# Other slots for the chain from xn to Softplus, and a last store in four tiles

**Profile.** One profiled execution on the slowest core, in us unless ns is written; L12 is line 12 of the kernel. 1 busy time (PEld: TensorE's weight loads), 2 busy tenths in 40 slices (PEclk: granted clock), 3 DMA queues, 4 the chain that ended last, 5 costly groups with the idle time before them and its releaser, 6 DMA issues.

```text
span 999.2 us, 17366 instructions; the slowest of 8 cores (988.1 to 999.2 us)
## 1 busy us (share of the span) xinstructions
PE 858.7 (86%) x6236; PEld 727.6 (73%) x6236; DVE 894.3 (89%) x893; ACT 909.7 (91%) x1720; POOL 699.1 (70%) x428
## 2 busy tenths in 40 slices
PE   4778988881589988998998899889999999997997
PEld 3767777771468766876787688778968887886786
DVE  3999999998879989999798899988998899898996
ACT  2989899999699989999999899999989988999992
POOL 0003000000599998999799899989998997999996
PEclk8989999995699999999899999999888888999999
DMA  9997899980013112212312432243134123223422
GB/s 251 321 329 269 281 323 346 343 303 20 18 36 93 44 46 91 91 48 90 87 43 43 95 87 53 44 89 89 45 55 129 44 43 77 53 43 53 96 59 57
DMA packets 40682, 118.13 MB, mean 118 GB/s; under 512 B 5043, under 2 KB 5043, under 8 KB 33430
## 3 DMA queue, kind: packets, MB, share of 16 engines
q1 hardware_dynamic: 40598, 117.04, 41.0%
HBM read 108.37 MB, written 8.65 MB: 117 GB/s over the span
## 4 chain that ended last, share of the span: by engine, by line
DVE 31%; PE 26%; ACT 23%; POOL 11%; issue 6%; SPq 1%; DMA 1%; POOLq 0%; DVEq 0%; ACTq 0%
DVE bT L824 11%; PE BP L1082 10%; ACT avals L538 10%; ACT bT L532 9%; POOL h L464 9%; DVE h L878 8%; PE Y L1040 8%; DVE bT L817 2%; DVE bT L819 2%; DVE bT L818 2%; DVE xt L780 2%; PE M L953 1%; PE Y L1059 1%; PE Y L1049 1%; PE M L938 1%
## 5 line engine op out<-in xcount | busy, mean ns | idle before, releaser
L464 POOL TENSOR_TENSOR h<-h,crep 128x1024 f32<-128x1024 f32 x256 | 604.1, 2376 | 28.0 <-DVE h L878 17.3
L532 ACT ACTIVATE bT<-duT,BT 128x512 f32<-128x512 f32 x512 | 363.1, 716 | 4.6 <-PE BP L1082 4.0
L538 ACT ACTIVATE avals<-delta,Aneg 128x512 f32<-128x512 f32 x512 | 360.6, 715 | 0.1
L1082 PE MATMUL BP<-ident,bT 128*128 128x128 f32 x2048 | 335.6, 290 | 27.4 <-DVE h L878 18.6
L878 DVE TENSOR_TENSOR_SCAN h<-avals,state,BP 128x512 f32<-128x512 f32 x256 | 310.3, 1263 | 32.7 <-PE BP L1082 28.3
L878 DVE TENSOR_TENSOR_SCAN h<-avals,BP 128x512 f32<-128x512 f32 x256 | 295.7, 1204 | 41.4 <-PE BP L1082 39.7
L1040 PE MATMUL Y<-ident,h 128*128 128x128 f32 x2048 | 320.5, 282 | 10.4 <-POOL h L464 10.3
L1082 PEld LDWEIGHTS BP<-ident,bT 128*128 128x128 f32 x2048 | 244.7, 147 | 115.6 <-DVE h L878 53.1
L1040 PEld LDWEIGHTS Y<-ident,h 128*128 128x128 f32 x2048 | 250.9, 145 | 13.0 <-POOL h L464 13.0
L462 POOL COPY state<-h 128x2 f32<-128x2 f32 x128 | 24.9, 195 | 185.9 <-DVE h L878 185.6
L1019 PEld LDWEIGHTS BP<-xt 128*128 128x128 f32 x426 | 55.2, 199 | 42.0 <-ACT xt L549 41.3
(11 more groups left out here) (165 smaller groups left out, 904.8 us busy)
## 6 DMA issues: line engine op xcount, KB each, us to landing
crep<-c_rows SPq DMA_DIRECT2D x128, 256.0 KB, 3.9
h<-in_L_attn_u SPq DMA_DIRECT2D x27, 1024.0 KB, 9.3
avals<-in_L_attn_u SPq DMA_DIRECT2D x26, 1024.0 KB, 9.2
duT<-in_L_attn_u SPq DMA_DIRECT2D x9, 1024.0 KB, 9.6
xt<-in_L_attn_u SPq DMA_DIRECT2D x8, 1024.0 KB, 8.3
out<-xt SPq DMA_DIRECT2D x8, 1024.0 KB, 8.1
delta<-in_L_ffn_weight SPq DMA_DIRECT2D x1, 1024.0 KB
c_rows<-dbl SPq DMA_DIRECT2D x8, 32.0 KB, 7.9
```

Of the source, the lines that this page charges most:

```text
L464: g.tensor_tensor(hn, hn, crep[:, step % NCREP].unsqueeze(1).to_broadcast([P, NC // 2, L]), ALU.mult).then_inc(prod_done, 1)
L532: ins = a.activation(bT[:, s % NB, i], duT[:, q, i], ACT.Copy, scale=BT[:, q, i, n:n + 1])
L538: a.activation(avals[:, (K * NS + n) % NA, c], delta[:, q, c], ACT.Exp, scale=Aneg[:, c, n:n + 1]).then_inc(a_ready, 1)
L1082: last = t.transpose(BP[unit % NBP][:, j * P:(j + 1) * P], bT[:, buffer, j, c * P:(c + 1) * P], ident[:, :])
```

**Old kernel.**

| | us |
|---|---|
| time, median of 3 | 996.47 (996.1 to 999.46) |
| the profiled execution, its own time | 1001.03 |
| its span on the slowest core (core 3) | 999.2 |
| TensorE busy | 858.7 |
| VectorE busy | 894.3 |
| ScalarE busy | 909.7 |
| GpSimd busy | 699.1 |

**Computes.**

```python
xn = (x - mean(x)) / sqrt(var(x) + 1e-5)          # x: 32 x 1024 x 512, float32
# selective scan, state size 16
x_dbl = xn @ W_x.T
delta_r, Bm, Cm = split(x_dbl, [64, 80])
delta = softplus(delta_r @ W_dt.T + b_dt)
A_bar = exp(delta[..., None] * -exp(log_A))
b_el  = delta[..., None] * Bm[:, :, None, :] * xn[..., None]
h[t]  = A_bar[t] * h[t-1] + b_el[t]                # along the 1024 positions
y = einsum('bldn,bln->bld', h, Cm) + xn * D_param
# linear layer with x and weight rounded to fp8 by one scale for the whole tensor
f = fake_quant_fp8(xn) @ fake_quant_fp8(weight).T + bias
out = x + y + f
```

**Modification.** Most entries of the slot tables get other numbers. The third and fourth projections to delta go from slots 22 and 23, where ScalarE's first two Softplus stood too, to 26 and 27, with those Softplus at 24 and 25. The range of slots with two decays has seven slots instead of six, and so has the range with none. The output of the last chunk is stored in four DMAs, each when its tile of Y has been taken, with a semaphore each.

```diff
-PE_AT = {"xnT0": 0, "xnT1": 2, "xnT2": 4, "xnT3": 6, "dbl": 8, "pre0": 17, "pre1": 18, "pre2": 22, "pre3": 23,
-         "BT": 25, "turn0": 30, "turn1": 33, "turn2": 36, "turn3": 39}
-PROJECT_AT = [8, 10, 12, 14]
-D_AT = [38, 44, 49, 57]
-FFN_AT = [20, 26, 34, 35, 41, 42, 46, 47]
-
-ACT_AT = {"xnT0": 2, "xnT1": 4, "xnT2": 6, "xnT3": 8, "dbl": 16,
-          "soft0": 22, "soft1": 23, "soft2": 26, "soft3": 27,
-          "BT": 30, "norm0": 46, "norm1": 49, "norm2": 52, "norm3": 55}
-
-TWO_DECAYS = range(16, 22)
-NO_DECAY = range(22, 28)
-
-DVE_AT = {"power0": 3, "power1": 5, "power2": 7, "power3": 8, "step": 16,
-          "turn0": 33, "turn1": 36, "turn2": 39, "turn3": 42}
+PE_AT = {"xnT0": 0, "xnT1": 1, "xnT2": 5, "xnT3": 6, "dbl": 10, "pre0": 19, "pre1": 20, "pre2": 26, "pre3": 27,
+         "BT": 30, "turn0": 33, "turn1": 36, "turn2": 39, "turn3": 42}
+PROJECT_AT = [10, 12, 14, 16]
+D_AT = [41, 47, 50, 57]
+FFN_AT = [22, 24, 29, 31, 35, 38, 44, 45]
+
+ACT_AT = {"xnT0": 3, "xnT1": 4, "xnT2": 8, "xnT3": 9, "dbl": 19,
+          "soft0": 24, "soft1": 25, "soft2": 29, "soft3": 30,
+          "BT": 34, "norm0": 49, "norm1": 52, "norm2": 55, "norm3": 58}
+
+TWO_DECAYS = range(17, 24)
+NO_DECAY = range(24, 31)
+
+DVE_AT = {"power0": 2, "power1": 3, "power2": 7, "power3": 8, "step": 18,
+          "turn0": 36, "turn1": 39, "turn2": 42, "turn3": 45}
...
+        last_stored = [sem(f"last_stored{i}") for i in range(NC)]
...
-            sp.wait_ge(y_taken, chunks * NC)
-            sp.dma_start(out_dram[chunks - 1], xt[:, (chunks - 1) % NX]).then_inc(stored, 16)
-            sp.wait_ge(stored, 16 * chunks)
+            for i in range(NC):
+                sp.wait_ge(y_taken, (chunks - 1) * NC + i + 1)
+                sp.dma_start(out_dram[chunks - 1][:, i], xt[:, (chunks - 1) % NX, i]).then_inc(last_stored[i], 16)
+            sp.wait_ge(stored, 16 * (chunks - 1))
+            for i in range(NC):
+                sp.wait_ge(last_stored[i], 16)
```

**Effect.** Change in run time: -1.3%.

The changed kernel takes 984.51 us (983.21 to 984.82, four runs) against 996.9 before: 12.4 us less, a ratio of 0.9869 with a 95% interval of 0.9848 to 0.9889. The quotient of the two medians, 0.9876, lies inside that interval.

The account below looks back on a forecast made before the run. The prediction took the engines as nearly balanced, a wait counting only where it reaches all, with GpSimd limiting the even chunks. From 996.5 us it took 8 for the loop and 1.5 for the last store: about 987, range 977 to 997.

Parts of the forecast that it names:

- What the change acts on is the Softplus stretch.: In the chunks, TensorE waits for Softplus at the third projection to delta: 2.86 us, 9.9 in six chunks; two slots nearly cover it.
- ScalarE's waits: In the loop, ScalarE reads dbl and xnT one slot (1.4 us) later, against waits of 1.7 and 1.2 us a chunk.
- the quarter: In the loop, three waits make 30.8 us but overlap, so a quarter was counted as saved, about 8 us.
- GpSimd's work limits the even chunks: In the even chunks, GpSimd's own work was said to limit the time, one reason to count about 8 of 30.8 us.
- The last store: At the kernel's end, storing tiles as they are taken leaves a quarter after the last take: 1.5 us off.
- The way to slower: In seven chunks, TensorE waits for dbl and bT, 1.2 us more each: about 1003 us; chance of slower 0.13.

**Why the time came close to the forecast, and which step missed.**

The forecast of 987 us, in a range of 977 to 997, held: 984.51. But the gain was placed in the wrong stage, and that its size came out near is in part luck.

**The main cause.** ScalarE sets the pace of the chunks, and before the change it stood for about 2.5 us of every other chunk at its copy of dbl, the projection of xn, waiting for TensorE to make it. With that copy alone one slot later the kernel of before took 993.68 us against 998.98, a ratio of 0.9944 (0.9923 to 0.9965); with the four copies to xnT one slot later as well, 0.9926 (0.9909 to 0.9942); in the other direction, the changed kernel with these five steps one slot earlier went from 984.5 to 991.5 us. So about half of the 1.3% (0.7% put in, 0.6% taken out) hangs on where ScalarE's steps stand behind TensorE's. How much of it is xnT's is not settled: it was not moved alone, and the two ratios overlap. In the traces the second to seventh chunk took 547.2 us before (in an execution 4 us above the median), 537.2 with dbl alone later and 533.4 after the whole change, and ScalarE was not busy for 15.9, 7.7 and 5.8 us of them (mean of the eight cores).

**The step that missed: "What the change acts on is the Softplus stretch."** The forecast saw TensorE standing 2.86 us at the third projection to delta until the Softplus freed its bank, and counted on the two slots by which that projection moved. Put back beside the Softplus, with all else changed, it cost nothing (984.27 us, ratio 0.9855); moved alone, in the kernel of before, it gave 0.25% (ratio 0.9975, 0.996 to 0.999). The waits of 2.86 us stood in the third and fifth chunk, where ScalarE waited only 0.6 and 0.8 us at dbl; with the projections moved alone they were gone, and those chunks took 89.5 us each, against 89.0 and 89.1 before. So they cost nothing that shows. In the second, fourth and sixth chunk TensorE's wait was for the most part a consequence. After dbl ScalarE has some ten microseconds of its own work up to the Softplus, without a wait; what it lost at dbl it brought to the Softplus, and there TensorE waited for it. With dbl alone one slot later ScalarE's wait there fell from 2.5 or 2.6 to 0.7 us in these chunks, and TensorE's wait for the Softplus from between 1.3 and 2.0 us to between 0.1 and 0.2, with its slots untouched. The engines wait in a ring, so it works the other way too: with the projections alone moved, ScalarE's waits at dbl and xnT and for the projections fell as well, from 15.2 to 9.8 us in the second to seventh chunk, and that is what can have given the 0.25%.

**ScalarE's waits** were named in the forecast as its last item in the loop, with the right mean size (1.7 us a chunk for dbl against 1.4 us for one slot), but pooled with the others and cut to a quarter, 8 us. The loop gave about 10, which is the 12.4 measured less 2.2 at the end; no run bears out the quarter, so that 8 came near 10 is luck. The reason given for the cut, that GpSimd's work limits the even chunks, is not borne out either: in the fourth chunk of the changed kernel ScalarE is busy for 88.59 of 88.64 us and GpSimd for 87.69, so GpSimd is close behind but not the limit, and in the third and fifth ScalarE is busy for 88.12 of 88.17 and 88.47 of 88.51 us, GpSimd for 84. The Trainium skill, page "Perfetto Trace Analysis", section "Identifying the Most-Contended Engine", says to take the engine with the highest occupancy, with TensorE judged by its arithmetic against peak or by its weight loads and not by the busy time of its matmuls, and the section behind it, "Optimization Strategy", to look for what ends that engine's gaps. The traces agree: ScalarE had the highest busy time of the loop before, 267.4 of 275.0 us in the third to fifth chunk against 258.0 for GpSimd and 209.6 for TensorE's weight loads, and the rows that ended its gaps named dbl and xnT.

**The last store** was put at 1.5 us, by 3.9 us for a 256 KB load against 8.1 for the whole 1 MB store in the loop, with something taken off for four transfers sharing the engines. It gave 2.2 us in the mean of the cores: at the idle end of the kernel the whole store landed in 4.2 us and the last quarter in 2.1, so nothing had to be taken off.

**The way to slower** that the forecast named, more decays brought forward and the first projection to delta in ScalarE's own dbl slot, came in a small part. No row shows TensorE waiting for dbl. TensorE's waits for bT grew from 1.6 to 7.0 us in the mean of the cores, but VectorE's waits for the transposed bT (BP) still halved, from 64.0 to 31.8 us on the slowest cores, so the cost stayed below what was saved.

**What stays open.** Both loop parts, ScalarE's five steps one slot later and the projections behind the Softplus, put into the kernel of before gave 0.9907; with 2.2 us for the store that is 0.9885, against 0.9869 (0.9848 to 0.9889) for the whole change. The new slots of the linear layer, of D, of TensorE's own xnT steps, and dbl's further two slots were not tried apart. Some 0.2% is left for them by the times, no more than the intervals are wide; between the two profiled executions the loop differs by more, 722.2 against 717.2 us in the mean of the cores, the first the longest and the second the shortest execution of its kernel, and no run says which of these slots gave it.

**What to carry to other kernels.**

When several engines wait for each other in a ring, start from the one that is busy longest and follow its own waits first; a wait seen on another engine just downstream may be the same time, passed on, or may cost nothing. Before moving the step where the wait is seen, move the step where the pacing engine lost the time: here one slot of its own work put ahead of a wait of 2.5 us took 1.84 us off it. A change of a slot table is best split into what moves the producer and what moves the reader, since the two can look alike in the trace.

**What the runs showed of the hardware that was not expected.**

At the quiet end of the kernel a store of 1,024 KB landed 4.2 us after its issue and one of 256 KB 2.1 us. The difference of 768 KB takes 2.1 us, or 0.7 us for 256 KB, which leaves about 1.4 us that do not depend on size, an estimate from these two sizes. While the bytes move the traces show 369 to 396 GB/s, and 256 KB in 0.7 us is about 375. The Trainium skill, page "DMA: Bandwidth & Descriptors", section "Anatomy of one DMA — SWDGE (gpsimd) path", gives a fixed part of about 2.0 us, for transfers that GpSimd issues. These stores are SyncE's, and the measured 1.4 us is what stands for them.

Slots also trade time between neighbouring chunks. In the changed kernel with the projections put back beside the Softplus, the second to seventh chunk took 91.8, 86.1, 92.4, 86.2, 90.5 and 86.5 us in the mean of the cores, and in the changed kernel itself, with them behind it, 91.1, 88.2, 88.7, 88.5, 89.7 and 87.1: quite another pattern, and sums of 533.5 and 533.4. A single chunk would have shown 2 us saved or nearly 4 lost.
